# Products with V in runs of eight, Silu from tanh, and a later load of the output projection in a fused Perceiver block

## The chip, the cores and the metric

The kernel runs on one core of a Trainium2 chip. The metric is the device time of one execution in microseconds, best when low; a median of several runs is shown. Beside it there is one profiled execution, whose trace all rows below come from.

## What is computed

For each of 4 batches, x (256 x 256) goes through three residual parts; normalisation is a layer norm without weights:

```python
x = x + xattn(norm(x), ctx)    # 16 heads of 16, keys and values from ctx (4096 x 128)
x = x + mamba(norm(x))         # in_proj, convolution over 4, silu, scan of 16 states, gate, out_proj
x = x + ffn(norm(x))           # quantised linear layers, square(relu(gate)) * up

# attention, per head: softmax(Q K^T / 4) V, then Wo
# mamba, E = 512:
xp, z = split(x @ in_proj_w.T)
xa = silu(conv(xp) + conv_b)
dl, Bm, Cm = split(xa @ x_proj_w.T)
delta = softplus(dl @ dt_proj_w.T + dt_proj_b)
h = exp(delta * A) * h + (delta * xa) * Bm    # for each position, 16 states
y = (sum over states of h * Cm + D * xa) * silu(z)
out = y @ out_proj_w.T
```

All in float32.

## The kernel before, in words

**One stream of steps.** Attention has 4 batches x 16 heads x 8 steps = 512 steps. A step T (batch b, head h, step s) has 512 of the 4096 keys. Two passes over the scores run beside each other. *Pass 1* (`pass1`, L670) works ahead, on the next head: scores of 128 queries with 512 keys in bf16 parts into one of three banks of `ps_m`, two such units a step; VectorE reduces each to its maximum (L1191, `reduce_unit`). *Pass 2* (`pass2`, L686) computes the scores again, transposed, with the maximum subtracted: two halves a step, each two matmuls of 256 columns (L695) into one of two banks of `ps_s`. ScalarE takes the exp of each half into `prob` (L895, `exp_step`). *Products with V* (`pv`, L699): in step T the four products of step T-1, 128 keys x 17 columns (16 of V and a one) with 256 queries in float32. Product j writes partitions 32j on of `ps_o`, so the four go to different column groups of the array; each has two weight loads and two matmul records. After the last step of a head ScalarE copies `ps_o` to `oT` (L900, `copy_sums`).

**What stands beside it.** A timetable (`_timetable`, L73) written by hand says at which (head, step) each other piece of work is issued: *bank* entries are fills of the two `misc` PSUM banks by TensorE (`fill`, L711) with a reader on ScalarE or VectorE, *job* entries are for the other engines. All engines walk the same list in the same order, each with its own instructions, and wait on semaphores. Each head has a fill for K of the next batch or heads (step 0, L729), for V (step 4, L743) and for the maxima (step 6, L757, L760); ScalarE copies K to `kpart` (once or twice, L917 to L920), V to `v_all` (L940) and the maxima (L946, L951). Attention of batch b stands beside the mixer (mamba) and FFN of batch b-1, from b = 1: output projection and in projection in heads 0 and 1, convolution taps to head 2 step 3, Silu in (2, 5), x projection in (2, 7), softplus in head 3, the 16 states of the scan from step 35 on to step 97 of the 128, one half state each 1.95 steps (decay, an exp on ScalarE at step 35 + int(1.95 m), L1021; scan on VectorE a step later, L1391; input, multiply and add on GpSimd, L1067, L1144, L1151). Then in head 12 the gate (`gate_y`, GpSimd, L1155), the out projection (`mixout` in (12, 5) and (12, 6), L811), and the FFN to the end of head 15. Mixer and FFN of batch 3 come behind the attention, alone (`LAST`, batch number `AFTER`).

**The order on TensorE in a step** (L864 to L876): first half of pass 2, a unit of pass 1, the fills of the step, second half of pass 2, a unit of pass 1, products with V of step T-1. TensorE, like each engine, waits in this order.

**DMA.** SP issues all DMAs (from L510). At the start it loads contexts and weights, `wout_s` (512 KB) last of the weights; TensorE waits for them ahead of step 0 (L860). In steps 1 to 6 of each head it loads the K and Q parts of the head three ahead into a slot of `kp` and `qp` (four slots). GpSimd's `q_parts` in (12, 7) waits for the load of head 15 (L1073).

## Time and profile before

| | |
|---|---|
| median of 3 runs | 1345.97 us (1341.33 to 1346.51) |
| the profiled execution, own time | 1340.68 us |
| its span, first to last instruction | 1338.9 us |
| mean granted TensorE clock | 0.946 |
| busy: TensorE matmul, VectorE, ScalarE, GpSimd | 86%, 77%, 71%, 45% |

The first pass 2 starts at 43 us; the last step of attention ends near 1183 us; the rest is mixer and FFN of batch 3 alone. Rows give times in microseconds from the start of the span, durations marked "mean" or a median in nanoseconds. PE is TensorE's matmuls, PEld its weight loads, DVE VectorE, ACT ScalarE, POOL GpSimd, SP the engine that issues DMAs. A row of the timeline may merge several instructions (x8); in brackets stands the idle time ahead of it and what ended it.

### The profile page before, as it was taken

To read this page: it belongs to the slowest core of one execution; us is meant where nothing else is said; L and a number is where in the kernel's file an instruction comes from. 1 tells how busy PE (TensorE), PEld (TensorE's weight loads), DVE (VectorE), ACT (ScalarE), POOL (GpSimd) and SP (SyncE) were. 2 spreads that over 40 slices of the span, in tenths; PEclk is the share of its full clock that TensorE was granted. 3 is DMA by queue.
4 is the path that set the end of the run, shared out by engine and by line. 5 is a ranking of instruction groups with operands and counts; after the bars stand their busy time and mean duration, and the time that the engine had idled before them with its cause. 6 is when DMAs were issued, how large, how long until landed. Compare 5 with 4: busy or idle time off the path is not lost.

```text
span 1338.9 us, 23705 instructions
## 1 busy us (share of the span) xinstructions
PE 1147.6 (86%) x8772; PEld 544.8 (41%) x8772; DVE 1028.6 (77%) x1880; ACT 946.2 (71%) x1970; POOL 597.5 (45%) x314
## 2 busy tenths in 40 slices
PE   6899999999889999989889999889899999872553
PEld 3344444445344435345344445345334334341221
DVE  7677977766599997767499997867479998625975
ACT  4486777777888887656888887756878886635422
POOL 5121046711269996111259997101248994001630
PEclk9898999999999999889999999979989999885997
DMA  4767655555446554435346554425345552011210
GB/s 147 97 130 153 103 99 83 95 93 99 73 92 125 119 116 80 66 62 111 57 96 127 119 115 84 73 51 113 51 82 108 99 96 36 1 41 21 70 37 8
DMA packets 67091, 114.79 MB, mean 86 GB/s; under 512 B 18080, under 2 KB 44576, under 8 KB 60416
## 3 DMA queue, kind: packets, MB, share of 16 engines
q1 hardware_dynamic: 66976, 113.27, 44.8%
q8 instruction: 70, 1.15, 0.4%
q14 instruction: 45, 0.37, 0.1%
HBM read 58.55 MB, written 1.18 MB: 45 GB/s over the span
## 4 chain that ended last, share of the span: by engine, by line
PE 45%; DVE 18%; POOL 16%; ACT 10%; issue 8%; DMA 2%; SPq 1%; POOLq 0%; DVEq 0%
PE ps_s L695 11%; PE ps_o L707 10%; PE ps_m L683 9%; POOL xc L1151 5%; DVE mx L1191 4%; ACT prob L895 3%; PE misc L729 3%; POOL hs L1144 3%; POOL wbuf L1144 2%; PE misc L743 2%; DVE wbuf L1391 2%; POOL wbuf L1067 2%; DVE hs L1391 2%; PE misc L790 2%; POOL xbuf L1067 1%
## 5 line engine op out<-in xcount | busy, mean ns | idle before, releaser
L1191 DVE TENSOR_REDUCE mx<-ps_m 128x1 f32<-128x512 f32 x1024 | 663.4, 683 | 201.9 <-PE ps_m L683 198.4
L895 ACT ACTIVATE prob<-ps_s 128x512 f32<-128x512 f32 x1024 | 580.1, 598 | 241.2 <-PE ps_s L695 236.8
L695 PE MATMUL ps_s<-qp,kp 98*128 98x256 bf16 x2048 | 403.5, 279 | 43.4 <-ACT prob L895 40.2
L683 PE MATMUL ps_m<-kp,qp 96*128 96x512 bf16 x1024 | 397.4, 390 | 19.3 <-DVE mx L1191 11.9
L707 PE MATMUL ps_o<-prob,v_all 128*17 128x256 f32 x4096 | 326.2, 391 | 0.1
L695 PEld LDWEIGHTS ps_s<-qp,kp 98*128 98x128 bf16 x2048 | 154.5, 99 | 360.8 <-ACT prob L895 245.2
L1102 POOL TENSOR_TENSOR krest<-krest,kpart 128x512 f32<-128x512 f32 x28 | 32.4, 1158 | 263.0 <-ACT kpart L918 263.0
L1109 POOL TENSOR_TENSOR kpart<-krest,kpart 128x512 bf16<-128x512 f32 x55 | 64.0, 1164 | 190.9 <-ACT kpart L936 187.6
L1067 POOL TENSOR_TENSOR xbuf<-u_s,bc 128x1024 f32<-128x1024 f32 x32 | 78.9, 2466 | 131.5 <-DVE u_s L1365 110.0
L707 PEld LDWEIGHTS ps_o<-prob,v_all 128*17 128x17 f32 x4096 | 68.2, 95 | 163.0 <-issue 140.4
L683 PEld LDWEIGHTS ps_m<-kp,qp 96*128 96x128 bf16 x1024 | 100.5, 98 | 58.2 <-DVE mx L1191 34.0
L1021 ACT ACTIVATE misc<-delta,a_s 128x255 f32<-128x255 f32 x192 | 83.5, 472 | 10.1 <-DVE wbuf L1391 6.4
L1067 POOL TENSOR_TENSOR wbuf<-u_s,bc 128x1024 f32<-128x1024 f32 x32 | 75.4, 2356 | 13.6 <-DMA bc<-bc_scratch 13.5
L1391 DVE TENSOR_TENSOR_SCAN hs<-misc,wbuf 128x512 f32<-128x512 f32 x48 | 58.4, 1216 | 9.2 <-issue 9.2
L1391 DVE TENSOR_TENSOR_SCAN wbuf<-misc,xbuf 128x512 f32<-128x512 f32 x48 | 58.4, 1216 | 6.6 <-POOL xbuf L1067 4.3
L743 PE MATMUL misc<-wv_s,ctx_c 128*128 128x128 f32 x448 | 59.4, 275 | 3.4 <-ACT kpart L918 3.4
L743 PEld LDWEIGHTS misc<-wv_s,ctx_c 128*128 128x128 f32 x448 | 58.5, 192 | 6.4 <-issue 4.5
L729 PE MATMUL misc<-ctx_c,wk_s 128*128 128x512 f32 x106 | 58.2, 631 | 3.0 <-DMA ctx_c<-in_ctxT 3.0
L1144 POOL TENSOR_TENSOR hs<-hs,bc 128x1024 f32<-128x1024 f32 x24 | 56.6, 2360 | 2.4 <-DVE hs L1391 2.4
L1151 POOL TENSOR_TENSOR xc<-xc,hs 128x1024 f32<-128x1024 f32 x24 | 56.6, 2356 | 1.9
L1151 POOL TENSOR_TENSOR xc<-xc,wbuf 128x1024 f32<-128x1024 f32 x24 | 56.5, 2355 | 1.9
L1144 POOL TENSOR_TENSOR wbuf<-wbuf,bc 128x1024 f32<-128x1024 f32 x24 | 56.5, 2356 | 0.0
(215 smaller groups left out, 1207.9 us busy)
## 6 DMA issues: line engine op xcount, KB each, us to landing
kp<-kpart SPq DMA_DIRECT2D x378, 128.0 KB, 3.3
ctx_c<-in_ctxT SPq DMA_DIRECT2D x109, 256.0 KB, 3.3
bc<-bc_scratch SPq DMA_DIRECT2D x128, 128.0 KB, 3.5
qp<-qpart SPq DMA_DIRECT2D x384, 8.0 KB, 3.2
wbuf<-in_winT SPq DMA_DIRECT2D x4, 1024.0 KB, 7.0
x_next<-in_x SPq DMA_DIRECT2D x8, 256.0 KB, 3.1
wbuf<-in_wgT SPq DMA_DIRECT2D x2, 512.0 KB, 4.3
out<-xm SPq DMA_DIRECT2D x4, 256.0 KB, 2.2
```

The costliest lines, as they stand in the source:

```text
L683: mm(ps_m[:, U % 3, :], qp[0:SROWS, slot, t * P:(t + 1) * P], kp[0:SROWS, slot, c * 512:(c + 1) * 512], start=True, stop=True).then_inc(s_ ...
L695: last = mm(ps_s[:, i % 2, j * NQ:(j + 1) * NQ], kp[0:MROWS, slot, k * P:(k + 1) * P], qp[0:MROWS, slot, :], start=True, stop=True)
L707: last = mm(ps_o[32 * j:32 * j + VW, 0:NQ], v_all[:, h, 4 * s + j, :], prob[:, s % 2, j * NQ:(j + 1) * NQ], start=(s == 0), stop=(s == STE ...
L729: last = mm(ps_x[:, :], wk_s[:, t * P:(t + 1) * P], src, start=True, stop=True)
L743: last = mm(ps_x[:, j * P:(j + 1) * P], src[:, j * P:(j + 1) * P], wv_s[:, t * P:(t + 1) * P], start=True, stop=True)
L895: f(prob[:, T % 2, half * 512:(half + 1) * 512], ps_s[:, i % 2, :], ACT.Exp).then_inc(s_exp, 1)
L1021: last = f(a_n[:, j * NQ + 1:(j + 1) * NQ], delta[:, e, 1:], ACT.Exp, scale=a_s[:, e, n:n + 1])
L1067: g.tensor_tensor(inputs[n % 2][:, :, :], u_s[:, :, :], bc[:, n % 2, 0:1, :].broadcast_to([P, ET, NQ]), ALU.mult).then_inc(s_dBu, 1)
L1144: g.tensor_tensor(h_n[:, :, :], h_n[:, :, :], bc[:, n % 2, 1:2, :].broadcast_to([P, ET, NQ]), ALU.mult).then_inc(s_hc, 1)
L1151: g.tensor_tensor(flat(y_s), flat(y_s), flat(h_n), ALU.add).then_inc(s_y, 1)
L1191: v.tensor_reduce(mx[:, head % 2, t, c:c + 1], ps_m[:, U % 3, :], AX_X, ALU.max).then_inc(s_red, 1)
L1391: v.tensor_tensor_scan(flat(h_n)[:, span], last_decays[n % 2][half] if b == AFTER else decay[:, :], flat(inputs[n % 2])[:, span], 0.0, ALU ...
```

## The change

Three things are changed.

*Runs of eight.* The products with V of two steps are issued together, in every even step T, for steps T-2 and T-1. `prob` has three buffers in place of two. The order on TensorE now differs by parity. Odd step: first half of pass 2, unit, fills, second half of pass 2, unit. Even step: fills, unit, first half of pass 2, unit, second half of pass 2, eight products.

*The out projection's weights* have no buffer of their own any more. They are loaded for each batch, at the gate in (12, 2), into the buffer of the scan's second input, behind a wait of SP for the last scan; for batch 3 into slot 0 of `kp`, behind a wait for all pass 2 products.

```diff
@@ -65,7 +65,7 @@
 ROUND = 1.5 * 2.0 ** 23
 TWO_ONES = 1.0 + 0x3F80 / 2.0 ** 23
 
-NFIRST, NWEIGHTS = 3, 7
+NFIRST, NWEIGHTS = 3, 6
 LOADS = 2 * len(PARTS_K) * 16
 SETUP, AFTER = -1, B
 
@@ -96,7 +96,12 @@
         for tap in range(4):
             for half in range(2):
                 job(*next(at), "tap", tap, half)
-        job(2, 5, "silu")
+        job(2, 4, "silu_set")
+        job(2, 5, "silu", 0)
+        job(2, 6, "silu_mul", 0)
+        job(2, 6, "silu", 1)
+        job(2, 7, "silu_mul", 1)
+        job(3, 0, "silu_back")
         bank(2, 7, "xproj")
         bank(3, 1, "dt", 0)
         bank(3, 2, "dt", 1)
@@ -307,7 +312,6 @@
         dtb_s = sb("dtb_s", [P, ET])
         a_s = sb("a_s", [P, ET, NS])
         d_s = sb("d_s", [P, ET, 1])
-        wout_s = sb("wout_s", [P, ET, D])
         id_f = sb("id_f", [P, P])
         id_b = sb("id_b", [P, P], BF16)
         wg_q = sb("wg_q", [P, DT, FI], BF16)
@@ -344,7 +348,7 @@
         qp = sb("qp", [P, RING, NQ], BF16)
         wo_s = sb("wo_s", [P, DT, D])
         sel = sb("sel", [P, VW])
-        prob = sb("prob", [P, 2, 4 * NQ])
+        prob = sb("prob", [P, 3, 4 * NQ])
         oT = sb("oT", [P, 2, NQ])
         mx = sb("mx", [P, 2, QT, NC])
         negm = sb("negm", [P, QT, 2])
@@ -365,9 +369,12 @@
         win_s = wbuf[:, :].rearrange("p (a b) -> p a b", a=DT)
         dA = wbuf[:, 0:ET * NQ].rearrange("p (a b) -> p a b", a=ET)
         hs = wbuf[:, ET * NQ:].rearrange("p (a b) -> p a b", a=ET)
+        wout_s = dA
+        wout_last = kp[:, 0, 0:2 * ET * D].bitcast(F32).rearrange("p (a b) -> p a b", a=ET)
         hs2 = sb("hs2", [P, ET, NQ])
         dtw_s = hs2[0:NS, 0:2, :].rearrange("p a b -> p (a b)")
 
+        silu_of = ((xc, delta), (zs, dBu))
         inputs = (dBu, dA)
         states = (hs, hs2)
         dbc = xn[0:NX, 0, :]
@@ -430,6 +437,7 @@
         s_on = sem("head_sums_divided")
         s_win = sem("in_proj_loaded")
         s_dtw = sem("dt_proj_loaded")
+        s_wout = sem("out_proj_loaded")
         s_ctx = {"K": sem("ctx_for_k_loaded"), "V": sem("ctx_for_v_loaded")}
         s_slot = [sem(f"head_slot{i}_loaded") for i in range(RING)]
         s_wo = sem("wo_loaded")
@@ -456,6 +464,7 @@
         s_tap = sem("convolution_taps")
         s_conv = sem("taps_added")
         s_silu = sem("silu_ready")
+        s_tanh = [sem("tanh_of_half_x_ready"), sem("tanh_of_half_z_ready")]
         s_nabs = sem("minus_abs_ready")
         s_se = sem("softplus_exp_ready")
         s_su = sem("softplus_u_ready")
@@ -541,6 +550,13 @@
                         sp.wait_ge(s_tern, 1)
                     sp.dma_start(win_s, winT).then_inc(s_win, 16)
                     sp.dma_start(dtw_s, dtwT).then_inc(s_dtw, 16)
+                    if b == AFTER:
+                        sp.wait_ge(s_s, B * 2 * NH * STEPS)
+                        sp.dma_start(wout_last, woutT).then_inc(s_wout, 16)
+                if what == ("gate_y",) and b != AFTER:
+
+                    sp.wait_ge(s_scan, nth_mix(b, 2 * NS, 2 * NS))
+                    sp.dma_start(wout_s, woutT).then_inc(s_wout, 16)
                 if what == ("dt", 0):
                     free_wait(sp, b, ("xproj",))
                     sp.dma_start(bcd, dbc[NS:NX, :]).then_inc(s_bcw, 16)
@@ -585,7 +601,7 @@
             load_first_ctx(2)
             load_first_ctx(3)
             load_weights(s_w, (cw_s, conv_w), (cb_s, conv_b), (xp_s, xprojT), (dtb_s, dtb), (a_s, A_log),
-                         (d_s[:, :, 0], Dw), (wout_s, woutT))
+                         (d_s[:, :, 0], Dw))
             for j in range(4):
                 sp.dma_start(sel[32 * j:32 * (j + 1), :], ident[0:32, 0:VW]).then_inc(s_wo, 16)
             load_ctx(0, "V", v_unit(0)[1])
@@ -698,14 +714,15 @@
 
             def pv(T):
 
-                head, s = (T - 1) // STEPS, (T - 1) % STEPS
+                head, first = (T - 2) // STEPS, (T - 2) % STEPS
                 h = head % NH
                 pe.wait_ge(s_exp, 2 * T)
-                if s == 0 and head:
+                if first == 0 and head:
                     pe.wait_ge(s_oT, head)
-                for j in range(4):
-                    last = mm(ps_o[32 * j:32 * j + VW, 0:NQ], v_all[:, h, 4 * s + j, :],
-                              prob[:, s % 2, j * NQ:(j + 1) * NQ], start=(s == 0), stop=(s == STEPS - 1))
+                for s in (first, first + 1):
+                    for j in range(4):
+                        last = mm(ps_o[32 * j:32 * j + VW, 0:NQ], v_all[:, h, 4 * s + j, :],
+                                  prob[:, (head * STEPS + s) % 3, j * NQ:(j + 1) * NQ], start=(s == 0), stop=(s == STEPS - 1))
                 last.then_inc(s_pv, 1)
 
             def fill(b, use):
@@ -806,9 +823,10 @@
                     t = use[1]
                     if t == 0:
                         pe.wait_ge(s_yz, nth_mix(b, 1, 1))
+                        pe.wait_ge(s_wout, nth_mix(b, 16, 16))
                     fill_wait(pe, b, use)
                     for e in range(ET):
-                        last = mm(ps_x[:, 0:D], y_s[:, e, t * P:(t + 1) * P], wout_s[:, e, :],
+                        last = mm(ps_x[:, 0:D], y_s[:, e, t * P:(t + 1) * P], (wout_last if b == AFTER else wout_s)[:, e, :],
                                   start=(e == 0), stop=(e == ET - 1))
                 if kind == "xqT":
                     pe.wait_ge(s_q8, nth_mix(b, 1, 1))
@@ -864,15 +882,24 @@
                 for h in range(NH):
                     for s in range(STEPS):
                         T = (b * NH + h) * STEPS + s
-                        pass2(b, h, s, 0)
-                        for U in units_at(T)[0]:
-                            pass1(U)
+                        ahead = units_at(T)
+                        if s % 2:
+                            pass2(b, h, s, 0)
+                            for U in ahead[0]:
+                                pass1(U)
                         for use in BANKS[b].get((h, s), []):
                             fill(b, use)
+                        if s % 2 == 0:
+                            for U in ahead[0]:
+                                pass1(U)
+                            pass2(b, h, s, 0)
+                            for U in ahead[1]:
+                                pass1(U)
                         pass2(b, h, s, 1)
-                        for U in units_at(T)[1]:
-                            pass1(U)
-                        if T:
+                        if s % 2:
+                            for U in ahead[1]:
+                                pass1(U)
+                        if T and T % 2 == 0:
                             pv(T)
 
 
@@ -892,11 +919,11 @@
                 for half in range(2):
                     i = 2 * T + half
                     act.wait_ge(s_s, i + 1)
-                    f(prob[:, T % 2, half * 512:(half + 1) * 512], ps_s[:, i % 2, :], ACT.Exp).then_inc(s_exp, 1)
+                    f(prob[:, T % 3, half * 512:(half + 1) * 512], ps_s[:, i % 2, :], ACT.Exp).then_inc(s_exp, 1)
 
             def copy_sums(head):
 
-                act.wait_ge(s_pv, head * STEPS)
+                act.wait_ge(s_pv, head * STEPS // 2)
                 f(oT[:, head % 2, :], ps_o[:, 0:NQ], ACT.Copy).then_inc(s_oT, 1)
 
             def work(b, what):
@@ -987,7 +1014,17 @@
                         last = f(dst[:, e, :], xpad[:, e, tap:tap + NQ], ACT.Identity, scale=cw_s[:, e, tap:tap + 1],
                                  bias=cb_s[:, e:e + 1] if tap == 0 else 0.0)
                     last.then_inc(s_tap, 1)
-                if kind == "silu":
+                if kind == "silu_set" and b != AFTER:
+                    nc.scalar.preload_act_table_set("exp_and_others")
+                if kind == "silu_back" and b != AFTER:
+                    nc.scalar.preload_act_table_set("natural_log_exp_and_others")
+                if kind == "silu" and b != AFTER:
+                    src, tmp = silu_of[what[1]]
+                    act.wait_ge(s_conv, nth_mix(b, 3, 3))
+                    if what[1]:
+                        free_wait(act, b, ("in", 3))
+                    f(tmp[:, :, :], src[:, :, :], ACT.Tanh, scale=0.5).then_inc(s_tanh[what[1]], 1)
+                if kind == "silu" and b == AFTER and what[1] == 0:
                     act.wait_ge(s_conv, nth_mix(b, 3, 3))
                     f(xc[:, :, :], xc[:, :, :], ACT.Silu).then_inc(s_silu, 1)
                     free_wait(act, b, ("in", 3))
@@ -1128,6 +1165,7 @@
                     g.tensor_tensor(flat(u_s), flat(delta), flat(xc), ALU.mult).then_inc(s_du, 1)
                 if kind == "start_y":
                     pool.wait_ge(s_du, nth_mix(b, 2, 2))
+                    pool.wait_ge(s_silu, nth_mix(b, 2, 2))
                     input_of(b, 0)
                     if b != AFTER:
                         g.tensor_tensor(y_s[:, :, :], xc[:, :, :], d_s[:, :, :].broadcast_to([P, ET, NQ]),
@@ -1344,6 +1382,11 @@
                     v.tensor_tensor(qpart[:, 2, t, :], qrest[:, t, :], qpart[:, 1, t, :], ALU.subtract).then_inc(s_q, 1)
 
 
+                if kind == "silu_mul" and b != AFTER:
+                    src, tmp = silu_of[what[1]]
+                    dve.wait_ge(s_tanh[what[1]], nth_mix(b, 1, 1))
+                    link(v.tensor_scalar(tmp[:, :, :], tmp[:, :, :], 0.5, 0.5, ALU.mult, ALU.add))
+                    v.tensor_tensor(src[:, :, :], src[:, :, :], tmp[:, :, :], ALU.mult).then_inc(s_silu, 1)
                 if kind == "softplus_nabs":
                     free_wait(dve, b, ("dt", 1))
                     v.scalar_tensor_tensor(u_s[:, :, :], delta[:, :, :], -1.0, delta[:, :, :], ALU.mult, ALU.min).then_inc(s_nabs, 1)
```

## Rows read from the trace of the kernel before

**Rows 1.** the page, part 1: busy us, share of the span, instructions.

```profile
PE 1147.6 (86%) x8772; PEld 544.8 (41%) x8772; DVE 1028.6 (77%) x1880; ACT 946.2 (71%) x1970; POOL 597.5 (45%) x314
```

**Rows 2.** the page, part 5: exp and the products with V over the whole span.

```profile
L895 ACT ACTIVATE prob<-ps_s 128x512 f32<-128x512 f32 x1024 | 580.1, 598 | 241.2 <-PE ps_s L695 236.8
L707 PE MATMUL ps_o<-prob,v_all 128*17 128x256 f32 x4096 | 326.2, 391 | 0.1
```

**Rows 3.** windows by stage: busy (x instructions) of each engine, clock, DMA share, GB/s.

```profile
51.60:295.80 244.20, 239.10 (x2040) 113.37 (x2040) 192.27 (x359) 187.35 (x383) 79.55 (x49) 0.99 0.60 107
295.80:393.00 97.20, 86.77 (x677) 44.32 (x677) 65.67 (x133) 75.89 (x158) 28.69 (x18) 0.98 0.48 91
393.00:512.00 119.00, 108.88 (x921) 48.93 (x919) 113.11 (x184) 104.66 (x230) 111.80 (x52) 1.00 0.57 118
512.00:599.00 87.00, 77.47 (x581) 38.40 (x581) 63.00 (x139) 54.02 (x108) 19.72 (x15) 0.90 0.37 62
```

**Rows 4.** the timeline of one clean step: start us, us, engine, line, tiles.

```profile
156.82 0.13 PEld L707 LDWEIGHTS ps_o<-prob,v_all 128*17 128x17 f32 x8 [0.32 <-issue]
157.38 0.39 PE L695 MATMUL ps_s<-qp,kp 98*128 98x256 bf16 x2
158.05 0.38 PE L683 MATMUL ps_m<-kp,qp 96*128 96x512 bf16 x1
158.36 0.63 PE L707 MATMUL ps_o<-prob,v_all 128*17 128x256 f32 x8
```

**Rows 5.** the timeline at a head's start, TensorE and ScalarE.

```profile
160.23 0.38 PE L695 MATMUL ps_s<-qp,kp 98*128 98x256 bf16 x2
160.65 0.60 ACT L895 ACTIVATE prob<-ps_s 128x512 f32<-128x512 f32 x1 [0.70 <-PE ps_s L695]
160.76 0.63 PE L707 MATMUL ps_o<-prob,v_all 128*17 128x256 f32 x8
161.45 0.38 ACT L900 ACTIVATE oT<-ps_o 128x256 f32<-128x256 f32 x1 [0.21 <-PE ps_o L707]
161.73 0.59 ACT L920 ACTIVATE kpart<-misc 128x512 bf16<-128x512 f32 x1
162.21 1.09 ACT L895 ACTIVATE prob<-ps_s 128x512 f32<-128x512 f32 x2
```

**Rows 6.** the timeline, a fill of V: eight float32 weight loads in the full array.

```profile
151.67 1.08 PEld L743 LDWEIGHTS misc<-wv_s,ctx_c 128*128 128x128 f32 x8
```

**Rows 7.** the timeline around Silu in batch 1.

```profile
348.18 1.28 ACT L992 ACT_TABLE_LOAD   x1
351.49 1.28 ACT L995 ACT_TABLE_LOAD   x1
353.44 0.40 PE L695 MATMUL ps_s<-qp,kp 98*128 98x256 bf16 x2 [3.17 <-ACT prob L895]
354.19 3.35 PE L796 MATMUL misc<-xc,xp_s 128*48 128x256 f32 x8
```

**Rows 8.** the window behind that: busy by engine, then clock, DMA share, GB/s.

```profile
353.40:358.00 4.60, 4.57 (x14) 1.88 (x14) 0.69 (x1) 1.79 (x6) 0.00 (x0) 0.63 0.01 4
```

**Rows 9.** groups by line of GpSimd and VectorE in the scan stretch, 393 to 512 us.

```profile
L1144 POOL TENSOR_TENSOR hs<-hs,bc 128x1024 f32<-128x1024 f32 x8 | 18.9, 2365 | 0.6 <-DVE hs L1391 0.6
L1067 POOL TENSOR_TENSOR xbuf<-u_s,bc 128x1024 f32<-128x1024 f32 x7 | 17.0, 2427 | 4.0 <-DMA bc<-bc_scratch 4.0
...
L1191 DVE TENSOR_REDUCE mx<-ps_m 128x1 f32<-128x512 f32 x119 | 74.3, 678 | 0.6 <-PE ps_m L683 0.5
```

**Rows 10.** groups by line and shape, whole span: scale, multiply, decay.

```profile
L1352 DVE TENSOR_SCALAR wbuf<-u_s 128x1024 f32<-128x1024 f32 x4 | 2.8, 688 | 1.1 <-ACT u_s L1007 1.1
L1365 DVE TENSOR_TENSOR u_s<-delta,xc 128x1024 f32<-128x1024 f32 x1 | 1.2, 1224 | 0.0
L1021 ACT ACTIVATE misc<-delta,a_s 128x255 f32<-128x255 f32 x192 | 83.5, 472 | 10.1 <-DVE wbuf L1391 6.4 <-DVE hs L1391 2.9 <-POOL u_s L1128 0.7
```

**Rows 11.** DMA issues: x count, KB each, us to landing.

```profile
wout_s<-in_woutT SPq DMA_DIRECT2D x1, 512.0 KB, 5.4
```

## The prediction

> **What bounds the kernel now.** I read the shares of the page first, then the windows by stage, then the timeline of single steps. No engine is full: TensorE is busy 86%, VectorE 77%, ScalarE 71%, GpSimd 45% [rows 1]. So the bound changes with the stage, and the windows show it [rows 3]. Batch 0 (first row) has no mixer beside it: TensorE is busy 239.1 of 244.2 us, VectorE 192, ScalarE 187; TensorE paces it. In the scan stretch of a later batch (393 to 512) GpSimd is busy 111.8 of 119.0 us and VectorE 113.1: these two pace it. Between scans (295.8 to 393 and 512 to 599) TensorE is busy about 89% and nobody is full: in-order TensorE with waits, at a granted clock of 0.98 and 0.90. The pattern comes three times.
>
> What a clean step is made of is in [rows 4]. From one run of products with V (156.82) to the next (158.36) are 1.54 us. The first matmul of pass 2 starts 0.56 us behind the run's start; pass 2, pass 1, pass 2, pass 1 take 0.22 us each (157.38 to 158.05, plus one); and the next run starts 0.31 us behind the start of the last pass 1 matmul, 0.09 more than its 0.22. So a run of four costs 0.65 us. Its eight records (two weight passes for each float32 product) span 0.63 us where one lasts 0.39 [rows 2, 4]: the last starts 0.24 us behind the first. Two passes at 0.24 make 0.48 us; about 0.17 us is entry and exit.
>
> ScalarE's part: an exp of 512 columns is 0.60 us alone and 0.54 in a row of two, and it starts 0.42 us behind its pass 2 matmuls (160.23 to 160.65) [rows 2, 5].
>
> **The change part by part.** (1) *Runs of eight.* 512 runs become 256. A run of eight is four passes, 4 x 0.24 + 0.17 = 1.13 us against 2 x 0.65 = 1.30: 0.17 us saved. If a pass needs only its 0.213 us (half of the 512-column pass 1 spacing would not allow less), 0.28 is the upper bound; if nothing overlaps behind the second pass, nothing is saved. I take 0.2 us, nearest to the measured 0.24, so 51 us if TensorE paced everything.
>
> It doesn't, and the longer run has a price: ScalarE's supply. Call the steps of a pair odd (O) and even (E); the run comes behind E. Count from the run's start. Pass 2 of O starts at 0.56 + 0.46 = 1.02, its exp at 1.44, and two exps in a row end at 2.52. The second product of E needs the bank of O's second exp: 0.11 us later (352.77 + 0.54 to 353.44 in [rows 7] is 0.13), 2.63; the run follows 0.31 behind: 2.95 us for a pair without a fill, against 3.08 now. In pairs with a fill (K in step 0, V in 4, the maxima in 6) the fill now stands ahead of E's products and covers this wait, so the full 0.2 is saved. At the head's start ScalarE must wait for the whole run before it copies the sums (0.07 us behind the run's end; 0.28 us to the next issue), then copies K (0.48) [rows 5]: this starts at 0.63 + 0.46 + 0.07 = 1.16 and O's exp at 1.92 in place of 1.44. E's second product is then at 3.17, the pair 3.49: 0.4 lost. Batch 0, per head: 3 x 0.2 - 0.4 = 0.2; 16 heads: 3 us. Between scans, about 66 steps of each of three batches (25 heads), mixer and FFN fills stand in the pairs too and cover the loop; some wait on VectorE, whatever the runs. I take 0.5 a head: 12 us (0 to 20).
>
> (2) *Scan stretch.* Per state GpSimd does three multiplies or adds of 2.36 to 2.43 us [rows 9]: 7.1, 114 us for 16 states, and the K parts stand beside them. It is busy 94% there [rows 3]. Shorter runs on TensorE can win only the rest, up to 4 us a batch. I take 1 us in all. VectorE reduces at 0.68 us, 119 times in 119 us [rows 9]: four a pair, so a pair is 4.0 us.
>
> (3) *Silu.* Now: table load, two Silus of 1024, table load back, all before the next exp: 348.18 to 352.78, 4.6 us. TensorE stands still 3.17 us for it, and the x projection that follows takes 3.35 us [rows 7] for 8 passes of 256 float32 columns, 1.7 at the pace of the 0.213 us pass: the clock was down at 0.63 over that stretch [rows 8], that is for most of it at 1.2 GHz, after the idle 3.2 us. Together 4.8 us a batch. After: the same two loads and two tanhs (1.05 us each by the nearest rows: the Silus fill the time between the loads, less than 2.1 us), but spread over steps 4 to 8, with exps between. Work of ScalarE from step 4's exps to step 7's end: 8 exps 4.3, load 1.28, tanhs 2.1, three small copies at the 0.38 of the sums' copy, 1.1: 8.8 us. TensorE needs 4 x 1.54 + 1.7 and the fill of the maxima, about as much, so the stall goes. Two things are given back: the load back meets two K copies and the sums (about 1 us late), and the first load 0.7 us. I take 3 us a batch: 9 us (0 to 14). VectorE gets for each Silu a scale 0.69 and a multiply 1.22 [rows 10]: 3.8 us a batch, in a stretch where it is a third idle (65.7 busy of 97.2 us [rows 3]); the three banks of pass 1 cover 1.9 us at a time, nearly three reductions. If that cover were gone: 11 us in all. The x projection comes a step behind the multiply.
>
> (4) *wout.* One load of 512 KB (5.4 us to landing [rows 11]) leaves the start, where it isn't what TensorE waits for: 0, at most 1 us won. It comes back once a batch on SP, behind a wait for the last scan. Behind it queue the head loads for head 15, which GpSimd's query parts wait for; the load is needed three steps later, beyond 5.4 us. One more issue, the size of a timeline row of SP, below 1 us, three times: 0, at most 2 us. For the last batch it goes into kp slot 0 behind all pass 2 products, some 100 us before use: 0. The third buffer of prob, the parity of the buffers and GpSimd's new wait on Silu (long done at step 2 of head 4) cost nothing.
>
> The sum: 3 + 12 + 1 + 9 = 25 us. The profiled execution took 1340.7; the median of the runs is 1346.0. From the median: **1321 us**.
>
> **A rule against it.** All eight weight loads of a run start within 0.13 us (the group is over in 0.13 us) [rows 4], so two sets are loaded ahead; no row shows a third set in the same columns. In the full array, eight loads of V in a row take 1.08 us for 8 x 0.107 of streaming [rows 6]: there, loads do hide under matmuls.
>
> The Trainium skill (TensorE: Matmul & The Clock Gate, part 3, "What overlaps and what doesn't") says that a weight load overlaps with running matmuls only when its row group differs. Here all products use all rows, so by that rule the third and fourth pass would show their loads. The V fills of the trace speak against it. With the rule the sum would lose the gain of the runs and be near 10 us.
>
> **The rivals.** *A. Long runs don't pipeline* (the last two passes show their loads, 0.1 us each, less than the 0.13 of the group [rows 4]: 1.13 + 0.2 = 1.33, nothing saved): only Silu is left, less the 0.4 at head starts of batch 0: 1346 - 9 + 3 = 1340. For: nothing shows the third set. Against: [rows 6]. Chance 0.12.
>
> *B. ScalarE starves in the scan stretch: slower.* E's first product stands 0.76 us ahead of the run, so its exps run from -0.34 to 0.8; until O's first (1.44) ScalarE is idle 0.65 us unless it has other work. In the scan stretch a pair is 4.0 us and ScalarE is busy 104.7 of 119 [rows 3], 3.5 us a pair; with 0.65 forced idle 4.2 and with waits on both sides more. The decays (2 x 0.47 [rows 10]) fall on even steps in the first half and fill the hole; from the middle of state 10 on (35 + 1.95 m, m from 21) they fall on odd steps and don't. If 0.45 us is lost in all 93 scan pairs, that is 42 us: 1321 + 42 = 1363. It decides from 0.27 us a pair, where it eats the 25. For: ScalarE 88% busy, VectorE 95%. Against: K, V and maxima copies fill the hole in three of four pairs, and GpSimd sets the pace there. Chance 0.12.
>
> *C. TensorE's savings count nearly everywhere*: ScalarE's order adapts, all 163 pairs outside the scans save 0.23 (37), Silu gives 12, the scans 6: 1291. For: TensorE at 98% in batch 0. Against: the loop above. Chance 0.2.
>
> *The forecast*, 1306 to 1336: 0.56.
>
> **How the numbers follow.** About 0.5% (6.7 us) can be told from no change: faster is below 1339. That holds for the forecast, C and some of A: 0.78; within 0.5%, most of A and the mild half of B: 0.12; slower, the rest of B: 0.10. The range goes from C's time down by a little to B at half strength: 1290 to 1346.
>
> **What would show it.** Runs: two runs of eight a four-step stretch, next pass 2 about 1.02 us behind the run's start (A: 1.2 or more). Pairs without a fill near 2.95, with the sums near 3.5. Batch 0 in 241 us and not 244. Scan stretch within 2 us of now (B: GpSimd gets idle time before its multiplies, ScalarE waits for pass 2). Silu: no idle of 3.2 us on TensorE, x projection at 1.7 us. The prediction is wrong if batch 0 gains over 10 us or loses, or if the scan stretch grows.

## The result and the profile after

| | before | after |
|---|---|---|
| median, 4 runs each | 1343.65 us (1338.14 to 1346.51) | 1319.73 us (1315.01 to 1324.75) |
| ratio, 95% interval | | 0.985 (0.981 to 0.989) |
| profiled execution's span | 1338.9 us | 1315.2 us |
| mean granted TensorE clock | 0.946 | 0.941 |

The change is 24 us faster by the medians, 20 by the ratio (15 to 26). Forecast were 1321 us and 25 us less. The total came out, the sum behind it mostly not: of its four terms one held (Silu), batch 0 and the scan stretch gave more than forecast and the stretch between the scans far less. That these misses cancel is luck. Two of the ten runs of experiment 3 below took 1620 and 1897 us, at mean granted clocks of 0.64 and 0.68; its ratio leaves them out, its median does not. In the lines of the changed kernel pass 1 is L699, pass 2 L711, the products with V L724, exp L922, the reduction L1229.

The page, busy time by engine, answers to [rows 1], and its part 5 to [rows 2]:

```profile
PE 1098.9 (84%) x8772; PEld 582.2 (44%) x8772; DVE 1031.7 (78%) x1892; ACT 934.6 (71%) x1970; POOL 597.2 (45%) x314
...
L922 ACT ACTIVATE prob<-ps_s 128x512 f32<-128x512 f32 x1024 | 565.3, 600 | 227.1 <-PE ps_s L711 222.5
...
L724 PE MATMUL ps_o<-prob,v_all 128*17 128x256 f32 x4096 | 280.6, 393 | 0.7 <-ACT prob L922 0.7
```

The same 4096 records of V take 280.6 us of TensorE and not 326.2: 45.6 us less, 0.18 for each merged run in records alone (the idle time at both ends is extra). Exp's own busy time hardly changes (the same work). VectorE has 12 instructions more, four of Silu in each of three batches, 11.6 us together; its reductions are busy 7.8 us less, so its total grows by 3.

The windows of the changed kernel, cut at the same places of the program as [rows 3] (batch 0, between scans, scan stretch, FFN part of batch 1):

```profile
51.60:292.00 240.40, 229.51 (x2056) 124.23 (x2056) 189.85 (x360) 184.97 (x387) 80.72 (x50) 0.99 0.62 110
292.00:388.00 96.00, 85.01 (x679) 46.67 (x680) 70.50 (x139) 75.78 (x159) 31.14 (x18) 0.96 0.46 88
388.00:500.00 112.00, 101.36 (x905) 52.15 (x897) 108.42 (x178) 99.53 (x220) 107.29 (x50) 0.98 0.59 122
500.00:589.00 89.00, 75.91 (x592) 41.25 (x584) 64.40 (x141) 55.09 (x112) 20.59 (x15) 0.90 0.39 69
```

In batch 0 TensorE is no longer full (229.5 of 240.4 us against 239.1 of 244.2): what it saved is 9.6 us, what the stage got is less. In the scan stretch VectorE is now busy 97% and GpSimd 96%. The cuts are not exact to a step, so gains by stage are read another way below.

A whole head of batch 0 in the timeline, answering to [rows 4]: the starts of the runs, and between them the pairs.

```profile
204.59 1.06 PE L724 MATMUL ps_o<-prob,v_all 128*17 128x256 f32 x16
...
208.33 1.06 PE L724 MATMUL ps_o<-prob,v_all 128*17 128x256 f32 x16
209.32 0.39 PE L711 MATMUL ps_s<-qp,kp 98*128 98x256 bf16 x2
...
211.62 0.56 PEld L724 LDWEIGHTS ps_o<-prob,v_all 128*17 128x17 f32 x16 [0.21 <-issue]
211.62 1.06 PE L724 MATMUL ps_o<-prob,v_all 128*17 128x256 f32 x16
...
215.32 1.06 PE L724 MATMUL ps_o<-prob,v_all 128*17 128x256 f32 x16
```

A run's sixteen records span 1.06 us, one lasts 0.39: the last starts 0.67 behind the first, three passes at 0.22. The next pass 2 starts 0.99 us behind the run's start (forecast 1.02). The sixteen weight loads are over in 0.56 us, so the third and fourth set load while products run. The pair with the V fill is 3.74 us, with the maxima 3.29, with K 3.70. In the kernel before, the steps with these fills took 0.89, 0.43 and 0.85 us more than a clean step, which leaves 2.85 us each time, against 3.08 for two clean steps of before: 0.23 us saved a pair.

The head's start, answering to [rows 5]: the run of step 0 starts at 201.24.

```profile
201.24 1.06 PE L724 MATMUL ps_o<-prob,v_all 128*17 128x256 f32 x16
...
202.36 0.38 ACT L927 ACTIVATE oT<-ps_o 128x256 f32<-128x256 f32 x1 [0.37 <-PE ps_o L724]
...
202.64 0.59 ACT L947 ACTIVATE kpart<-misc 128x512 bf16<-128x512 f32 x1
...
203.12 2.18 ACT L922 ACTIVATE prob<-ps_s 128x512 f32<-128x512 f32 x4
...
203.78 0.39 PE L711 MATMUL ps_s<-qp,kp 98*128 98x256 bf16 x2 [0.29 <-ACT prob L922]
...
204.59 1.06 PE L724 MATMUL ps_o<-prob,v_all 128*17 128x256 f32 x16
```

ScalarE waits for the whole run, copies sums and K, and takes its first exp 1.88 us behind the run's start (forecast 1.92). TensorE stands for ScalarE ahead of the even step's first product (0.29 us by the row). The pair takes 3.35 us, 0.27 more than before (forecast 0.4 more). A head: 3 x 0.23 - 0.27 = 0.42 less, measured 14.56 to 14.09.

Silu in batch 1, answering to [rows 7, 8]; L1018 and L1020 are the two table loads, L1026 the tanhs, L813 the x projection:

```profile
340.00 1.28 ACT L1018 ACT_TABLE_LOAD   x1
...
341.95 0.39 PE L711 MATMUL ps_s<-qp,kp 98*128 98x256 bf16 x2 [0.64 <-ACT prob L922]
...
342.26 1.06 ACT L1026 ACTIVATE delta<-xc 128x1024 f32<-128x1024 f32 x1
...
344.97 1.06 ACT L1026 ACTIVATE xbuf<-zs 128x1024 f32<-128x1024 f32 x1
...
345.37 1.93 PE L813 MATMUL misc<-xc,xp_s 128*48 128x256 f32 x8 [0.89 <-DVE xc L1389]
...
350.17 1.28 ACT L1020 ACT_TABLE_LOAD   x1
```

The idle 3.17 us are gone. A wait of 0.89 us for VectorE's multiply has taken their place, and the x projection takes 1.93 us and not 3.35: the granted clock was 1.00 from 345 to 348 us.

**By stage.** ScalarE's copies of a head's sums mark the heads; the time from one copy to a later one is the stage. For heads 5 to 11 of batch 1 the two marks of before are at 397.09 and 510.44 us, of after at 388.83 and 500.44. All such differences of the two profiled executions, and in the last column the sums for another execution of the changed kernel, the control of experiment 6:

```
                  batch 0   batch 1   batch 2   batch 3    sum    control
heads 1-15          -6.7                                   -6.7     -6.3
heads 0, 1                    -0.3      -0.3      -0.3     -0.9     +2.2
head 2 (Silu)                 -3.5      -3.6      -3.5    -10.6    -10.6
heads 3, 4                    +2.2      +2.1      -2.9     +1.5     +1.0
heads 5-11 (scan)             -1.7      -3.3      +1.1     -4.0     -3.0
heads 12-15 (FFN)             +0.1      -1.9      -2.6     -4.4     +4.3
behind attention                                           +1.3     -0.5
```

Batch 0 and Silu are the same in both executions. The stages between the scans are not: in the control heads 0 and 1 of batches 2 and 3 ran at a granted clock of 0.96 and not 1.00, heads 12 to 15 of batch 3 at 0.86 (74.8 us) and not 0.97 (67.8 us).

### The profile page after: what moved, and what is told of

It reads as the page before. It is cut to its first block, busy times and chain, and to the rows that moved or that the text cites. A ratio compares the mean times of both kernels' runs of the same rounds, so it can differ in the third digit from the quotient of the medians.

```text
span 1315.2 us, 23724 instructions
## 1 busy us (share of the span) xinstructions
PE 1098.9 (84%) x8772; PEld 582.2 (44%) x8772; DVE 1031.7 (78%) x1892; ACT 934.6 (71%) x1970; POOL 597.2 (45%) x314
## 4 chain that ended last, share of the span: by engine, by line
PE 54%; DVE 19%; ACT 11%; issue 7%; POOL 5%; DMA 3%; SPq 1%; DVEq 0%; POOLq 0%
PE ps_o L724 13%; PE ps_s L711 13%; PE ps_m L699 11%; DVE mx L1229 5%; ACT prob L922 3%; PE misc L746 3%; PE misc L760 3%; DVE hs L1434 2%; PE misc L774 2%; PE misc L807 2%; POOL xc L1189 2%; DVE wbuf L1434 2%; POOL hs L1182 1%; PE misc L829 1%; DMA bc<-bc_scratch 1%
## 5 line engine op out<-in xcount | busy, mean ns | idle before, releaser
L1229 DVE TENSOR_REDUCE mx<-ps_m 128x1 f32<-128x512 f32 x1024 | 655.6, 683 | 178.6 <-PE ps_m L699 176.2
L922 ACT ACTIVATE prob<-ps_s 128x512 f32<-128x512 f32 x1024 | 565.3, 600 | 227.1 <-PE ps_s L711 222.5
L711 PE MATMUL ps_s<-qp,kp 98*128 98x256 bf16 x2048 | 402.6, 279 | 33.0 <-ACT prob L922 32.4
L699 PE MATMUL ps_m<-kp,qp 96*128 96x512 bf16 x1024 | 388.5, 389 | 20.0 <-DVE mx L1229 12.8
L711 PEld LDWEIGHTS ps_s<-qp,kp 98*128 98x128 bf16 x2048 | 169.8, 99 | 293.4 <-ACT prob L922 175.6
L724 PE MATMUL ps_o<-prob,v_all 128*17 128x256 f32 x4096 | 280.6, 393 | 0.7 <-ACT prob L922 0.7
L724 PEld LDWEIGHTS ps_o<-prob,v_all 128*17 128x17 f32 x4096 | 95.6, 98 | 110.2 <-issue 58.7
L699 PEld LDWEIGHTS ps_m<-kp,qp 96*128 96x128 bf16 x1024 | 101.7, 100 | 73.7 <-DVE mx L1229 37.5
L774 PE MATMUL misc<-sel,oT 128*128 128x17 f32 x256 | 36.9, 258 | 24.8 <-issue 17.2
```

Source lines behind the costliest of these rows:

```text
L699: mm(ps_m[:, U % 3, :], qp[0:SROWS, slot, t * P:(t + 1) * P], kp[0:SROWS, slot, c * 512:(c + 1) * 512], start=True, stop=True).then_inc(s_ ...
L711: last = mm(ps_s[:, i % 2, j * NQ:(j + 1) * NQ], kp[0:MROWS, slot, k * P:(k + 1) * P], qp[0:MROWS, slot, :], start=True, stop=True)
L724: last = mm(ps_o[32 * j:32 * j + VW, 0:NQ], v_all[:, h, 4 * s + j, :], prob[:, (head * STEPS + s) % 3, j * NQ:(j + 1) * NQ], start=(s == 0 ...
L922: f(prob[:, T % 3, half * 512:(half + 1) * 512], ps_s[:, i % 2, :], ACT.Exp).then_inc(s_exp, 1)
L1229: v.tensor_reduce(mx[:, head % 2, t, c:c + 1], ps_m[:, U % 3, :], AX_X, ALU.max).then_inc(s_red, 1)
```

## The experiments

The theory: merged runs save TensorE 0.2 us a pair, ScalarE's supply takes part of it back, GpSimd and VectorE hide it in the scan stretch; Silu's stall and the slow clock behind it are removed. The rivals: Silu did it all; the new order did it and not the length of the runs; a slower clock swallows Silu's gain. Ratios are to the kernel before on the same chip. The edits are shown by their main lines.

**1. The runs alone.** The timetable's old entry and the old Silu in the changed kernel:

```diff
-        job(2, 4, "silu_set")
-        job(2, 5, "silu", 0)
-        job(2, 6, "silu_mul", 0)
-        job(2, 6, "silu", 1)
-        job(2, 7, "silu_mul", 1)
-        job(3, 0, "silu_back")
+        job(2, 5, "silu")
```

> The changed kernel with the Silu part undone: one Silu job in step 5 of head 2 with both table loads around it, as before. Everything else (runs of eight, parity order, late load of the weights) stays. Theory (the parts add up: runs 16 us, Silu 9 us): 9 us slower than the changed kernel, about 1329 against 1320, ratio to the kernel before 0.988; TensorE idle 3.2 us in head 2 again, x projection 3.4 us. Rival (the Silu gain is swallowed by a slower clock in head 3, as the trace shows head 3 and 4 of batches 1 and 2 each 1.1 us slower than before): within 3 us of the changed kernel.

1331.6 us, ratio 0.993 (0.989 to 0.997): 10 us faster than before, 10 us slower than the changed kernel's 0.985. The step back to the old Silu costs what the theory said (9); TensorE's stall and the slow x projection are back (3.40 and 3.32 us). The runs alone give 10 us where it had 16.

**2. Silu alone**, the opposite edit in the kernel before.

> The kernel before with the Silu part alone. Theory: 9 us faster than before, 1335 against 1344, ratio 0.993; head 2 takes 3.5 us less, heads 3 and 4 give 2 back in batches 1 and 2. Rival (most of the 25 us is the Silu): 15 us or more faster. Rival (clock): within 3 us of before.

1333.7 us, ratio 0.994 (0.991 to 0.997): 8 us faster. The two parts add up to 18 us, with the 20 (15 to 26) of the whole inside what can be told. "Silu did it all" is out. Head 2 takes 19.6 us and not 22.75, and heads 3 and 4 take 37.5, 36.9 and 36.9: in batch 2 as before (36.85), in batch 1 0.6 us longer, with head 4 at a granted clock of 0.91. So most of the two us that the changed kernel gives back there do not belong to Silu and the load back of its table; my reading ahead of this run was wrong.

**3. The new order without long runs.** Products with V in each step, in fours; `pv` and the wait of `copy_sums` are put back to fit:

```diff
-                        if T and T % 2 == 0:
+                        if T:
                             pv(T)
```

> The changed kernel, with the order of the changed kernel by parity, but products with V issued each step in runs of four, as before. Theory (the gain of the runs is 0.23 us for each merged pair of runs, where TensorE paces): the 16 us of the runs are lost, 1336, and the odd order costs ScalarE or VectorE some more, up to 1342; a pair in batch 0 without a stall takes 3.08 again. Rival (the gain comes from fills ahead of pass 2, not from the length of the run): within 5 us of the changed kernel.

**4. Long runs in the old order.**

```diff
-                        if s % 2:
-                            pass2(b, h, s, 0)
-                            for U in ahead[0]:
-                                pass1(U)
+                        pass2(b, h, s, 0)
+                        for U in units_at(T)[0]:
+                            pass1(U)
                         for use in BANKS[b].get((h, s), []):
                             fill(b, use)
...
                         pass2(b, h, s, 1)
```

> Runs of eight as in the changed kernel, but the order on TensorE of the kernel before in every step (half of pass 2, unit, fills, half of pass 2, unit), the run at the end of the even steps. Theory (long runs starve ScalarE unless a fill stands ahead of the even step's products): in pairs with a fill TensorE now waits for the exp ahead of the second product, 0.3 us a pair, so 5 to 15 us slower than the changed kernel (1325 to 1335). Rival (the order is indifferent): within 3 us.

Experiment 3: 1347.6 us, ratio 1.004 (1.001 to 1.008). Experiment 4: 1358.4 us, ratio 1.013 (1.009 to 1.017). Both have the tanh. With experiment 2 and the changed kernel they make a square (experiment 2 has the early load of the weights and two buffers of `prob`, the others the late load and three):

```
ratio to before      runs of four    runs of eight
order of before      0.994           1.013
order by parity      1.004           0.985
```

Each half alone costs (some 14 and 26 us against Silu alone), and both together win 12. This was in neither theory: I had expected experiment 3 at 1336 to 1342 us, and the old order with long runs 5 to 15 us slower than the changed kernel, where it is 37. The timeline of experiment 4 in batch 0, the pair with the maxima and the next run's first products:

```profile
201.10 1.06 PE L724 MATMUL ps_o<-prob,v_all 128*17 128x256 f32 x16
202.09 0.39 PE L711 MATMUL ps_s<-qp,kp 98*128 98x256 bf16 x2
202.32 0.38 PE L699 MATMUL ps_m<-kp,qp 96*128 96x512 bf16 x1
202.54 0.38 PE L711 MATMUL ps_s<-qp,kp 98*128 98x256 bf16 x2
202.76 0.38 PE L699 MATMUL ps_m<-kp,qp 96*128 96x512 bf16 x1
203.18 0.39 PE L711 MATMUL ps_s<-qp,kp 98*128 98x256 bf16 x2
203.40 0.38 PE L699 MATMUL ps_m<-kp,qp 96*128 96x512 bf16 x1
203.62 0.52 PE L774 MATMUL misc<-sel,oT 128*128 128x17 f32 x4
...
204.59 1.06 PE L724 MATMUL ps_o<-prob,v_all 128*17 128x256 f32 x16
```

Between 202.76 and 203.18 TensorE stands 0.2 us for the exp that frees the bank, and only then comes the fill (L774) that could have covered it. The pair takes 3.49 us, against 3.51 in two steps of before and 3.29 in the changed kernel: the whole gain is given back here, and in the pair at the head's start more than that (3.58 us against 3.08 before). Batch 0 (heads 1 to 15) takes 235.8 us against 230.2 and 223.6. In experiment 3 the clean steps take 1.54 us as in [rows 4] (rows of experiment 3):

```profile
208.97 0.63 PE L723 MATMUL ps_o<-prob,v_all 128*17 128x256 f32 x8
...
210.51 0.63 PE L723 MATMUL ps_o<-prob,v_all 128*17 128x256 f32 x8
```

and batch 0 takes 233.4. What the order costs with short runs stands mostly behind batch 0: by the marks, against experiment 2, batch 0 takes 2.5 us more, heads 0 and 1 2.4, heads 3 and 4 5.7 and heads 5 to 11 3.3 (sums of three batches). It was not taken apart further.

**5. The K fill in step 2**, in the pair that waits (head 4 keeps step 0, head 3 step 4):

```diff
-            s = K_STEP.get(h, 0)
+            s = K_STEP.get(h, 2)
-K_STEP = {3: 4}
+K_STEP = {3: 4, 4: 0}
```

> The changed kernel with one time table entry moved: the fill of K stands in step 2 of each head and not in step 0 (step 4 in head 3 as before; step 0 in head 4). Theory (ScalarE's copies of K behind the sums make the pair of steps 1 and 2 0.5 us longer than its 2.85, and this pair has no fill to cover them): with the fill in that pair, batch 0 takes 0.2 to 0.3 us less a head, 4 us in all, and the whole kernel 3 to 8 us less: about 1313. Rival (it only moves the wait to the pair of step 0, which then has no fill): within 2 us of the changed kernel. Slower is possible between the scans, where the other fills were placed around step 0.

1335.1 us, ratio 0.996 (0.993 to 0.998): 14 us slower than the changed kernel, and my expectation failed. In batch 0 it won 1.0 us. The pair of step 0, now without a fill, takes 2.93 us, as the prediction's loop had it (2.95):

```profile
198.74 1.06 PE L724 MATMUL ps_o<-prob,v_all 128*17 128x256 f32 x16
...
201.67 1.06 PE L724 MATMUL ps_o<-prob,v_all 128*17 128x256 f32 x16
```

The loss is in the scan stretch, heads 5 to 11: +7.4, +9.5 and +1.9 us against the changed kernel. There the fills have one PSUM bank and not two (the other holds the decay). The waits of TensorE from 388 to 500 us of this run name it:

```profile
PE misc L760 <- DVE krest L1359: 10.2, 7, 2.6
```

The V fill of step 4 waits seven times for VectorE's subtraction of K, which reads that bank in step 3, behind its scans.

**6. The load back of the table in step 3 of head 3**, twice, the second time beside a control:

```diff
-        job(3, 0, "silu_back")
+        job(3, 3, "silu_back")
```

> The changed kernel with the load back of the Exp and Ln table in step 3 of head 3 and not in step 0 of it, away from the copy of the sums and of K. Theory (the load back, 1.28 us on ScalarE at a head's start, is part of why heads 3 and 4 got slower): heads 3 and 4 together 1 us faster a batch, 2 to 4 us in all. Rival (these heads are paced by GpSimd's chain into the scan and by the clock): within 1.5 us of the changed kernel.

> The changed kernel itself, as the control for the next run on the same chip: 1320 us, ratio to the kernel before 0.985 within its interval.

> The load back of the Exp and Ln table in step 3 of head 3 again, beside the control. The first run gave 1316 us with heads 3 and 4 1.2 us shorter in one batch, 0.4 us longer and 0.7 us longer in the others, and heads 0 and 1 longer by 1.5 us each batch: nothing that adds up to 4 us. Theory (no effect that can be told): within 2 us of the control. Rival (the move is worth 4 us): 3 to 5 us below the control.

1315.9 us, ratio 0.982 (0.976 to 0.987), the first time; 1320.7 us, 0.985 (0.981 to 0.990), the second, beside 1317.3 us, 0.983 (0.978 to 0.988) of the control. No effect that can be told. The control's trace showed something else, below.

**7. Who paces the scan stretch.** GpSimd's add of a state's term to y, on 32 of 1024 columns (the sum in y is left out beside attention), in both kernels:

```diff
-                    g.tensor_tensor(flat(y_s), flat(y_s), flat(h_n), ALU.add).then_inc(s_y, 1)
+                    g.tensor_tensor(flat(y_s)[:, 0:32], flat(y_s)[:, 0:32], flat(h_n)[:, 0:32], ALU.add).then_inc(s_y, 1)
```

> The kernel before with GpSimd's add of each state's term to y cut to 32 of 1024 columns (the rest of y's sum is left out), 2.3 us less of GpSimd's 7.1 us a state. Theory (GpSimd paces the scan stretch to within 2%, but VectorE and TensorE stand close behind): heads 5 to 11 take about 1 us less each batch than 113.4, 1 to 3%. Rival (GpSimd alone holds it): 10 us less or more.

> The changed kernel with the same add of GpSimd cut to 32 columns. Theory (GpSimd hides the gain of the runs of eight in the scan stretch): heads 5 to 11, 28 pairs, now gain what they gain in batch 0, 0.1 to 0.2 us a pair: 3 to 6 us a batch less than the other kernel with the cut add, against 1.7 and 3.3 us less and 1.1 us more with the full add. Rival (VectorE, 95% busy, or ScalarE holds it): no more difference than with the full add.

Then VectorE's scans too, on 128 of 512 columns (most of the states is left out):

```diff
-                    v.tensor_tensor_scan(flat(h_n)[:, span], last_decays[n % 2][half] if b == AFTER else decay[:, :],
-                                         flat(inputs[n % 2])[:, span], 0.0,
+                    part = slice(half * E, half * E + (E if b == AFTER else 128))
+                    v.tensor_tensor_scan(flat(h_n)[:, part], last_decays[n % 2][half] if b == AFTER else decay[:, 0:128],
+                                         flat(inputs[n % 2])[:, part], 0.0,
```

> The kernel before with GpSimd's add to y cut to 32 columns and VectorE's scans beside attention cut from 512 to 128 columns (the rest of the states is left out). With GpSimd's cut alone heads 5 to 11 took 112.7, 111.7 and 104.3 us, so GpSimd alone doesn't pace them. Theory (VectorE stands right behind GpSimd): now VectorE has some 0.9 us less in each half state, and heads 5 to 11 drop to TensorE's and ScalarE's own pace, about 107 to 109 us. Rival (ScalarE and the order on TensorE pace them): 111 to 113 us.

> The changed kernel with the same two cuts. Theory (GpSimd and VectorE together hide the runs' gain in the scan stretch): heads 5 to 11 take 3 to 6 us less a batch than in the kernel before with the two cuts, 0.47 a head in batch 0 being 3.3 for seven heads. Rival (ScalarE can't be refilled there, the loop behind the long run): no difference, or longer.

Each of these four ran once: in the kernel before 1342.1 us with the first cut and 1329.2 with both, in the changed kernel 1310.4 and 1287.4. Heads 5 to 11 in us, batches 1, 2 and 3, from the marks of the one profiled execution of each:

```
                      kernel before          changed kernel         difference
whole work            113.4  114.0  104.6    111.6  110.7  105.7    -1.7  -3.3  +1.1
add cut               112.7  111.7  104.3    108.7  111.2  104.5    -4.0  -0.4  +0.2
add and scans cut     109.3  109.6   97.5    103.1  103.1   96.7    -6.2  -6.5  -0.8
```

The marks of the last row for batch 1, in the changed kernel with both cuts:

```profile
388.89 0.38 ACT L927 ACTIVATE oT<-ps_o 128x256 f32<-128x256 f32 x1 [0.37 <-PE ps_o L724]
...
491.99 0.39 ACT L927 ACTIVATE oT<-ps_o 128x256 f32<-128x256 f32 x1 [0.37 <-PE ps_o L724]
```

In the kernel before, with nearly a third of GpSimd's work gone the stretch shrank by 0.4 to 2.3 us, and with VectorE relieved too by 4 to 7. In the changed kernel with both cuts the runs' gain of 6 us (0.23 us for each of 28 pairs is 6.4) shows in batches 1 and 2. With GpSimd's cut alone it was expected to show already; it does so in batch 1 only, where -4.0 is not far from the control's -3.3 with the whole work.

The same marks cut the stretch in two, and the two parts are paced differently (batches 1 and 2; a star marks a granted clock of 0.97, all others are 1.00):

```
                      kernel before     changed kernel    difference
heads 5-8
whole work            64.8   65.1       61.5   62.1       -3.3   -3.0
whole work, control                     61.7   62.8       -3.1   -2.3
add cut               65.7   64.5       61.4   62.0       -4.3   -2.4
add and scans cut     64.4   64.4       59.9   59.9       -4.5   -4.5
heads 9-11
whole work            48.6   48.9       50.1*  48.6       +1.6   -0.3
whole work, control                     48.4   48.6       -0.2   -0.4
add cut               47.0   47.2       47.3   49.2*      +0.3   +2.0
add and scans cut     44.9   45.2       43.2   43.2       -1.7   -2.0
```

In heads 5 to 8 GpSimd and VectorE do not pace the kernel before: with both relieved it loses only 0.4 to 0.7 us there, and most of the runs' gain shows with the whole work (16 pairs at 0.23 are 3.7 us). In heads 9 to 11 next to nothing of it shows (12 pairs would be 2.8), GpSimd's cut frees 1.5 to 1.7 us in the kernel before, both cuts 3.7, and only with both does the changed kernel gain. In batch 3 the gain hardly shows (0.8 us with both cuts); K and V fills of later batches are missing there, so fewer pairs have a cover, but this was not tried.

## Why the prediction held, and where it didn't

- **The run's cost held.** Saved were 0.23 us a pair, for 0.2 with bounds 0 and 0.28. Rival A (long runs don't pipeline) is out: three passes behind the first at 0.22 us, sixteen loads in 0.56. The Trainium skill's rule (TensorE: Matmul & The Clock Gate, part 3, "What overlaps and what doesn't"), that a load hides only under products of another row group, is not what these rows show: all products use all rows, and pass follows pass without its load. Rival A's 1340 us had a slip: 16 head starts at 0.4 are 6.4 us and not 3.
- **Batch 0: mechanism right, size off.** 3 us were forecast, 6.7 came. The price at the head's start was 0.27 and not 0.4. Part of this is a slip in the sum: it takes two exps in a row as 1.14 us there and as 1.08 elsewhere, and with 1.08 the pair comes to 3.42 us (0.34 lost), against 3.35 measured. The saving was 0.23 and not 0.2: 0.42 a head and not 0.2. A small difference of larger terms doubles on such errors.
- **Between the scans: the step that failed.** "I take 0.5 a head: 12 us" had no row beneath it but the full TensorE. Heads 0, 1, 3, 4 and 12 to 15 gave 3.8 us together in one execution, Silu's part among it, and took 7.5 us more than before in the control's. At the full clock heads 0 and 1 gained 0.3 us together (41.66 to 41.33), and in head 3 of batches 1 and 2 TensorE's saving is not seen at all (18.08 before, 18.01 in the control; in batch 3 0.9 us are seen, 17.24 against 18.10 in experiment 2). Head 4, where the scan starts, got 1.0 us longer in batches 1 and 2. The prediction had the fills "cover the loop; some wait on VectorE, whatever the runs". But the new order moves where they wait. The fill of step 2 (transposes of the next batch's normalised x) now stands first in its step, so all of the step's products wait behind it for VectorE's subtraction of K, which stands behind softplus. In head 4 of batch 1, the kernel before and the changed kernel:

```profile
382.27 0.63 PE L666 MATMUL misc<-id_f,xn 128*128 128x128 f32 x4 [0.90 <-DVE krest L1321]
```

```profile
373.15 0.63 PE L682 MATMUL misc<-id_f,xn 128*128 128x128 f32 x4 [3.31 <-DVE krest L1359]
374.73 1.90 PE L724 MATMUL ps_o<-prob,v_all 128*17 128x256 f32 x14
```

Before, TensorE's longest wait in this head is 1.1 us. Behind the one of 3.31 the granted clock falls: it is 0.51 from 374.3 to 377.6 us, and the run of eight takes 1.90 us. The windows of head 4, before and after:

```profile
378.32:397.09 18.77, 15.47 (x133) 7.16 (x131) 16.79 (x28) 14.25 (x31) 16.44 (x8) 1.00 0.44 73
```

```profile
369.04:388.83 19.79, 15.89 (x132) 8.13 (x131) 16.45 (x28) 13.91 (x31) 16.88 (x8) 0.91 0.41 63
```

So there are 0.6 us more of idle time, and a slower stretch that takes back what the runs save. Experiments 1 and 3 and the control have this wait too (3.3, 2.5 and 3.3 us) and head 4 at 19.8 to 21.2 us, experiment 3 with runs of four: this wait goes with the order. Experiment 4, in the old order, has the short wait here and one of 1.9 us for pass 1, and 22.0 us at a clock of 0.84 in batch 1, so with long runs this head is slow in either order. In experiment 2 the clock fell here once (0.91 in batch 1) with no wait above 0.9 us. That the long wait brings the clock down is therefore argued from its place and not shown; moving this fill to another step was not tried.

- **Scan stretch: 1 us forecast, 4 came (3.0 in the control).** The prediction had GpSimd and VectorE pace all of it and hide the gain. That holds for heads 9 to 11 only, and there VectorE has to be relieved too. In heads 5 to 8 it is wrong: what is left to pace them are TensorE and ScalarE, which wait for each other there, and 2.3 to 3.3 us a batch came through in batches 1 and 2. A share of 94 to 95% over the whole stretch hid this. Rival B (ScalarE starves there, slower) is out: with both engines relieved the changed kernel is 6 us faster in batches 1 and 2 and not slower.
- **Rival C (nearly everything counts, 1291 us) is out** by the total; 0.23 us a pair counts in batch 0, less the head's start, and in heads 5 to 8 of batches 1 and 2.
- **Silu: 9 us forecast, 8 measured alone, 10 as what its removal costs.** The working held: the stall and the slow x projection go, some comes back. Of what was forecast to come back the first load's 0.7 us are there (TensorE waits 0.64 us for the exp behind it, at 341.95), but not the load back of the table (moving it had no effect that can be told). In its place came the 0.89 us for VectorE's multiply ahead of the x projection. In batch 3 the kernel before also ran head 3, behind Silu, at a granted clock of 0.84 (21.18 us), experiment 2 at 1.00 (18.10 us): a price of the old Silu that the prediction didn't have.
- **The late load of the weights** was costed at nothing. No experiment isolates it. In batch 1 GpSimd's query parts waited 2.72 us for the Q parts of head 15 where they had waited 1.88, in the direction that the prediction named.
- **What was missing: the order.** The prediction had the loop that makes the fill ahead of the even step's products necessary, but costed only the changed kernel, and never the run of eight without its order. The square of experiments 2, 3 and 4 with the changed kernel shows that the order is worth 37 us to the long runs.

## What to carry to other kernels

A longer run of products on the in-order engine saves its entry and exit, but starves whoever feeds on its other results; work that depends on nobody has to be put where that wait falls, and the two edits must be tried together, since each alone can lose. Work that does wait for somebody makes everything behind it wait when it is moved ahead. Two engines busy near 95% over a long stretch need not pace all of it: cut the stretch finer, and relieve both before you say what they hide. A difference of two terms of a few tenths of a microsecond per step is best forecast with a wide range, and a stage without a worked pair shouldn't carry half of the sum.

## What wasn't expected of the hardware

In these traces a stage's time goes with its granted clock, which differs between executions of the same kernel. The windows (length, busy time of each engine, granted clock, DMA share, GB/s) of head 3 of batch 1, first in the changed kernel's profiled execution, then in the control's:

```profile
349.76:369.04 19.28, 18.86 (x140) 9.87 (x138) 14.85 (x35) 16.35 (x34) 2.34 (x2) 0.91 0.49 106
```

```profile
349.80:367.81 18.01, 17.22 (x140) 9.31 (x138) 14.85 (x35) 16.18 (x34) 2.49 (x2) 1.00 0.59 115
```

The same instructions take 1.27 us more where the granted clock is 0.91 on the mean, that is where a part of the stretch runs at 1.2 and not at 2.4 GHz. In the changed kernel's execution that part is seen in one run of eight (it starts at 353.80 us):

```profile
353.80 1.89 PE L724 MATMUL ps_o<-prob,v_all 128*17 128x256 f32 x16
```

1.89 us and not 1.06. TensorE was busy without a gap from 350.0 to 353.4 us ahead of it, on projections with 16 rows among other work, so this fall did not need the long idle time that I had taken for its cause around Silu, and that stands ahead of the fall in head 4. Heads 0 and 1 of batch 2 go the other way, 41.4 us at 1.00 in the changed kernel's execution and 43.0 at 0.96 in the control's. The control's six runs go from 1313 us, at a mean clock of 0.943, to 1328 us at 0.934, the others in between in both; so a part of such a spread goes with the clock. Single profiled executions can't be compared below 2 us a stage, and in heads 12 to 15 of batch 3 not below 7.
